# Folding the closing join into the second expert loop, and regrouping one step of the second attention

## The chip, the cores and the metric

One core of one Trainium2 chip runs the whole program in one launch. The metric is the device time of one execution in microseconds (us), as the median of several runs. The kernel before takes 3060.81 us (three runs, 3060.34 to 3061.3).

## The reference

Two layers over 16 sequences of 512 tokens with 128 features (8192 tokens). In each layer:

```
xn = layernorm(x)
s  = attention(xn)               # layer 1: projected by cproj at its end
g  = silu(mixture_of_experts(xn))
x  = x + s * g
```

Layer 0 has plain attention with 16 heads. Layer 1 has causal latent attention with 16 heads of 32 latent features. The mixture sends each token to 2 of 8 experts (128 to 512 to 128 features); all tokens also go through one shared expert, which layer 1 adds at a tenth of its size:

```
out  = sum over the two chosen experts of weight * (silu(x W1 + b1) W2 + b2)
out += 0.1 * (silu(x Ws1 + bs1) Ws2 + bs2)
y    = y @ cproj_w.T + cproj_b   # the last lines of the second attention
```

All arithmetic is in float32.

## The kernel before

The program is a row of stages. Each stage is a block in which every engine runs its own instruction stream, and the streams meet at semaphores. The stages are: constants, prepare, attention 0, experts 0, `head` (joins layer 0 and normalizes again), `attend_latent` (second attention, with the routing of tokens in it), experts 1, `combine`. Between stages the results lie in HBM.

**Second attention** (`attend_latent`, L1857). It works through 64 units: 16 sequences by 4 groups of 4 heads. A unit has four steps, `kb` = 0 to 3, one for each block of 128 keys. Because the mask is causal, step `kb` has 512 - 128 `kb` columns of queries, so steps 2 and 3 are the narrow ones. In each step TensorE (PE) makes scores (`scores`, L2352, 3 PSUM banks in turn), ScalarE (ACT) takes their exponential (`weigh`, L2150), GpSimd (POOL) zeroes what the mask forbids (L2138), and two steps later (`LAG = 2`) PE multiplies with the values (`with_v`, L2425). Between these lie row maxima for units ahead (`for_maxima`, drained by VectorE, DVE), projections for units ahead (`project`, `make_q`) and transposes. The order on each engine is written out by hand in its `step` function. The PSUM bank of `make_q` comes free when ACT has finished the exponential of step 2's first scores.

Transfers: in step 0 SP loads 128 rows of `xn` twice into `tile_rows` (L2054, two copies, one for each scatter by POOL) and then issues the 12 transfers of `place` (L2041). In step 2 SP loads values (L2028). ACT issues at the end of its step 1, after it has copied the last unit's output to `o` (L2207), two transfers of the row maxima `mT` into the next unit's queries (L2214) and then three transfers of `x_parts` (L2224), which the next unit's projections `z` and `zr` (L2403) read.

**Experts** (`experts`, L880). 104 tiles of 256 rows, 72 of them routed and 32 of the shared expert. For tile t PE transposes the rows of tile t+1 (L998), multiplies up for t (L1007) and down for t-1 (L1018); ACT applies silu; DVE copies the transposed rows to `xT` (L1094) and takes the product out of PSUM (`leave`, L1106 to L1117). POOL scatters routed rows to HBM (`routed`, L1042), ACT stores shared rows (`shared`, L1057). SP loads rows four tiles ahead (L970, L975) and weights (L979, L981, L986).

**`combine`** (L1137) runs behind experts 1. For each of 16 sequences SP loads five tensors of 256 KB (L1175: `x`, `s`, `shared` and the two halves of `routed`). PE transposes `s` (L1203) and multiplies it with `cprojT` (L1217). DVE makes two additions and a copy (L1229, L1231, L1234), ACT a silu (L1187), DVE bias, product and the last addition (L1242, L1245, L1247), and ACT stores the result (L1189).

Of the kernel before, what the change touches and what calls it, by code (L numbers as in the profile page):

```python
# [23 lines left out]
F32 = mybir.dt.float32  # L24
# [855 lines left out]
def experts(nc, L, next_layer, w):  # L880
# [7 lines left out]
    with ExitStack() as ctx:  # L888
# [8 lines left out]
        xT = sb(f"c{l}_xT", [P, 2, SLOTS])  # L897
# [10 lines left out]
            S("turned"), S("xT"), S("h_mm"), S("h"), S("y_mm"), S("y"))  # L908
        if next_layer:
# [14 lines left out]
        def each_tile(eng, step):  # L924

            def turn(shared):
                def body(tt):
                    for i in range(N):
                        step(tt, i, shared)
                return body  # L930
            turn(False)(0)
            with eng.Fori(1, ROUTED_TURNS) as tt:
                turn(False)(tt)

            turn(True)(ROUTED_TURNS)
# [3 lines left out]
            turn(True)(TURNS - 1)  # L939

# [11 lines left out]
        with nc.Block() as block:  # L952
            @block.sync
            def _(sp):
                def step(tt, i, shared):
# [5 lines left out]
                    first_shared = isinstance(tt, int) and tt == ROUTED_TURNS  # L961
                    if shared and l == 0 and not first_shared:
# [5 lines left out]
                    if shared:  # L968
                        src = shared_in[bass.ds(t - ROUTED, 1)]
                        sp.dma_start(rows[:, i, :, 0:P], src.rearrange("o p a n -> (o p) a n")  # L970
                                     ).then_inc(rows_in[i], 16)
                        if not first_shared:
                            return
# [15 lines left out]
                each_tile(sp, step)  # L989

            @block.tensor
            def _(pe):
                def turn(tt, i):
# [3 lines left out]
                    for a in range(HALVES):  # L997
                        mm = pe.transpose(ps_x[:, a * P:(a + 1) * P], rows[:, i, a, 0:P], w["ident"][:, :])  # L998
                    mm.then_inc(turned, 1)

                def go_up(tt, i, shared):
# [4 lines left out]
                    for j in range(FB):  # L1006
                        mm = pe.matmul(ps_h[s][:, j * SLOTS:(j + 1) * SLOTS], up[:, i, j * P:(j + 1) * P], xT[:, s, :],  # L1007
# [13 lines left out]

                def step(tt, i, shared):
                    nt, ni = follow(tt, i, 1)
                    if inside(N * nt + ni, ETILES):
                        turn(nt, ni)
                    go_up(tt, i, shared)
                    before = follow(tt, i, -1)
# [3 lines left out]
                turn(0, 0)  # L1031
# [4 lines left out]
            def _(pool):  # L1036
# [11 lines left out]
                loop(pool, ROUTED_TURNS, body)  # L1048
                for i in range(N):
# [3 lines left out]
            def _(act):  # L1053
# [6 lines left out]
                def step(tt, i, shared):  # L1060
# [11 lines left out]

                    before = follow(tt, i, -1)
# [4 lines left out]
                store(TURNS - 1, N - 1)  # L1078
                for i in range(N):
                    act.wait_ge(shared_out[i], 16 * (SHARED // N))  # L1080

            @block.vector
            def _(dve):
                def turn(tt, i, shared):
# [9 lines left out]
                    dve.tensor_copy(xT[:, i % 2, :], ps_x[:, 0:SLOTS]).then_inc(xT_done, 1)  # L1094

                def leave(tt, i, before, shared):
# [4 lines left out]
                    if before is not None:  # L1101
# [6 lines left out]
                    if l == 1:  # L1108
                        dve.tensor_tensor(y[:, i], made, b2[:, i, :].unsqueeze(1).to_broadcast([P, HALVES, P]),
                                          ALU.add).then_inc(biased, 1)  # L1110
                        dve.wait_ge(biased, t + 1)
                    if shared:
                        dve.tensor_scalar(y[:, i], y[:, i], 0.1, None, ALU.mult).then_inc(y_done, 1)
# [6 lines left out]

                def step(tt, i, shared):
# [13 lines left out]


def combine(nc, L, w):  # L1137

    with ExitStack() as ctx:
        sb, psum, sem = alloc(nc, ctx)  # L1140
        S = lambda name: L.semaphore(f"e_{name}")
        N = 4
        TURNS = BATCH // N
        x, s_in, shared, first, second = (
            sb(f"e_{n}", [P, N, TPB, P]) for n in ("x", "s", "shared", "first", "second"))
        ffn, silu, out, sT = (sb(f"e_{n}", [P, N, TPB, P]) for n in ("ffn", "silu", "out", "sT"))
        ps_t = [psum(f"e_ps_t{i}") for i in range(N)]
        ps_s = [psum(f"e_ps_s{i}") for i in range(N)]
        batch_in = [S(f"batch_in{i}") for i in range(N)]
        out_out = [S(f"out_out{i}") for i in range(N)]  # L1150
        summed, gated, stored, partial, product, biased = (
            S("summed"), S("gated"), S("stored"), S("partial"), S("product"), S("biased"))
        turned, sT_done, s_mm = S("turned"), S("sT"), S("s_mm")
        view = lambda a: a.rearrange("(b t p) n -> b p t n", t=TPB, p=P)
        loads = [(x, L.x_in), (s_in, L.s), (shared, L.shared), (first, L.routed[0:TOKENS, :]),
                 (second, L.routed[TOKENS:2 * TOKENS, :])]
        LOADS = len(loads)

        def each_batch(eng, step):

            def body(bb):
                for i in range(N):
                    step(bb, i)
            loop(eng, TURNS, body)

        with nc.Block() as block:
            @block.sync
            def _(sp):
                def step(bb, i):
                    b = N * bb + i  # L1170

                    wait(sp, stored, b - N + 1)
                    wait(sp, turned, b - N + 1)
                    for dst, src in loads:
                        sp.dma_start(dst[:, i], view(src)[bass.ds(b, 1)].rearrange("o p t n -> (o p) t n")  # L1175
                                     ).then_inc(batch_in[i], 16)

                each_batch(sp, step)

            @block.scalar  # L1180
            def _(act):
                def step(bb, i):
                    b = N * bb + i
                    act.wait_ge(summed, b + 1)

                    wait(act, stored, b - N + 1)
                    act.activation(silu[:, i], ffn[:, i], ACT.Silu).then_inc(gated, 1)  # L1187
                    act.wait_ge(stored, b + 1)
                    act.dma_start(view(L.x_out)[bass.ds(b, 1)].rearrange("o p t n -> (o p) t n"), out[:, i]  # L1189
                                  ).then_inc(out_out[i], 16)  # L1190

                each_batch(act, step)
                for i in range(N):
                    act.wait_ge(out_out[i], 16 * TURNS)

            @block.tensor
            def _(pe):
                def turn(bb, i):
                    b = N * bb + i
                    pe.wait_ge(batch_in[i], 16 * LOADS * (bb + 1))  # L1200
                    wait(pe, sT_done, b - N + 1)
                    for t in range(TPB):
                        mm = pe.transpose(ps_t[i][:, t * P:(t + 1) * P], s_in[:, i, t], w["ident"][:, :])  # L1203
                    mm.then_inc(turned, 1)

                def step(bb, i):

                    b = N * bb + i
                    if isinstance(bb, int) and bb == 0 and i == 0:
                        turn(0, 0)  # L1210
                    if not (isinstance(bb, int) and bb == TURNS - 1 and i == N - 1):
                        turn(bb + (i + 1) // N, (i + 1) % N)
                    pe.wait_ge(sT_done, b + 1)
                    wait(pe, stored, b - N + 1)
                    for t in range(TPB):
                        columns = ps_s[i][:, t * P:(t + 1) * P]
                        mm = pe.matmul(columns, sT[:, i, t], w["cprojT"][:, :], start=True, stop=True)  # L1217
                    mm.then_inc(s_mm, 1)

                each_batch(pe, step)  # L1220

            @block.vector
            def _(dve):
                def add_up(bb, i):

                    b = N * bb + i
                    dve.wait_ge(batch_in[i], 16 * LOADS * (bb + 1))
                    wait(dve, gated, b - N + 1)
                    dve.tensor_tensor(ffn[:, i], first[:, i], second[:, i], ALU.add).then_inc(partial, 1)  # L1229
                    dve.wait_ge(partial, b + 1)  # L1230
                    dve.tensor_tensor(ffn[:, i], ffn[:, i], shared[:, i], ALU.add).then_inc(summed, 1)  # L1231
                    dve.wait_ge(turned, b + 1)
                    wait(dve, s_mm, b - N + 1)
                    dve.tensor_copy(sT[:, i].rearrange("p t n -> p (t n)"), ps_t[i][:, :]).then_inc(sT_done, 1)  # L1234

# [1401 lines left out]
```

## Time and profile before

| what | value |
|---|---|
| median of three runs | 3060.81 us |
| the profiled execution's own time | 3063.33 us |
| its span, first to last instruction | 3061.5 us |
| mean granted TensorE clock | 0.935 of full speed |
| busy, share of span: PE, DVE, ACT, POOL | 87%, 63%, 47%, 39% |

The profile is one execution. Busy shares are means over stages with different limits, so each stage is read by itself. "Idle before" an instruction comes with what released it. [...]

### The profile page before, as it was taken

Reading aid. Unit: us, or ns where it says so; the run is one execution under the profiler, and the core shown is the slowest. Engines: PE = TensorE matmul, PEld = TensorE weight load, DVE = VectorE, ACT = ScalarE, POOL = GpSimd, SP = SyncE. Lnnn points to the kernel's source line nnn. Section 1 sums busy time; section 2 is a strip of 40 time slices with the busy share of each in tenths; the row PEclk is TensorE's granted clock in tenths of the full one; section 3 lists DMA queues with packets and bytes.
Section 4 is the critical chain, followed back from the end, with each engine's and each line's share of the span. In section 5 each row is a group of like instructions: output and inputs, shape, how many; then the busy total and the mean of one; then the engine's idle time right before and its main releaser. Section 6 shows DMA issues by size and latency. Waiting matters only on the chain. (4 is left out here: it accounts for less than half of the span.)

```text
span 3061.5 us, 62739 instructions
## 1 busy us (share of the span) xinstructions
PE 2650.9 (87%) x15822; PEld 1815.2 (59%) x15822; DVE 1942.8 (63%) x4723; ACT 1429.7 (47%) x2253; POOL 1192.2 (39%) x1686
## 2 busy tenths in 40 slices
PE   3649999999999959999673899999999998999984
PEld 2425555554555459999662455555555555999974
DVE  2678888888888613322275777777777773333327
ACT  0316666666666612222261355666666564444431
POOL 1031221122112135550011677877777773555100
PEclk9969999999999979999855899999999999999996
DMA  6844344444444266662492777777777774777439
GB/s 223 265 90 72 68 72 71 74 69 68 75 72 72 52 250 211 213 208 90 110 309 77 174 180 176 178 181 177 178 180 183 176 177 131 229 230 225 122 97 278
DMA packets 518972, 465.58 MB, mean 152 GB/s; under 512 B 120336, under 2 KB 378224, under 8 KB 516592
## 3 DMA queue, kind: packets, MB, share of 16 engines
q1 hardware_dynamic: 453584, 370.19, 50.2%
q10 hardware_dynamic: 45312, 38.82, 5.3%
q0 software_dynamic: 20000, 55.68, 5.1%
q8 instruction: 33, 0.54, 0.1%
q14 instruction: 43, 0.35, 0.0%
HBM read 221.14 MB, written 115.41 MB: 110 GB/s over the span
## 5 line engine op out<-in xcount | busy, mean ns | idle before, releaser
L1539 DVE TENSOR_REDUCE d_maxima<-d_ps_m 128x1 f32<-128x512 f32 x1024 | 676.2, 688 | 102.7 <-PE d_ps_m L1612 93.4
L1504 ACT ACTIVATE d_probs<-d_ps_s 128x1024 f32<-128x1024 f32 x512 | 503.7, 1022 | 369.3 <-PE d_ps_s L1593 369.3
L2158 ACT ACTIVATE d_probs<-d_ps_s 128x512 f32<-128x512 f32 (+1 forms) x704 | 370.5, 557 | 313.1 <-PE d_ps_m L2390 155.4
L1612 PE MATMUL d_ps_m<-d_k,d_q 96*128 96x512 f32 x1024 | 397.5, 432 | 19.6 <-DVE d_ps_o L1520 19.1
L1018 PEld LDWEIGHTS c_ps_y<-c_down,c_hT 128*128 128x128 f32 x3328 | 405.6, 192 | 11.0
L1018 PE MATMUL c_ps_y<-c_down,c_hT 128*128 128x128 f32 x3328 | 406.3, 275 | 0.0
L1007 PE MATMUL c_ps_h<-c_xT,c_up 128*128 128x256 f32 x1664 | 400.1, 384 | 0.0
L1472 POOL DMA_INDIRECT slots_in<-d_rows,d_index x128 | 124.0, 969 | 690.7 <-DMA d_rows<-xn 631.7
L1042 POOL DMA_INDIRECT routed<-c_y,c_tags x288 | 277.3, 963 | 289.3 <-DVE c_y L1117 214.5
L2256 DVE CUSTOM_DVE_ANT_0 d_masked<-d_ps_m,mask 128x384 f32<-128x384 f32 (+1 forms) x512 | 302.7, 621 | 131.6 <-PE d_ps_m L2390 129.9
L1612 PEld LDWEIGHTS d_ps_m<-d_k,d_q 96*128 96x128 f32 x1024 | 196.0, 192 | 275.7 <-DVE d_maxima L1539 220.9
L1593 PE MATMUL d_ps_s<-d_q,d_k 98*128 98x512 f32 x1024 | 333.0, 407 | 0.0
L1007 PEld LDWEIGHTS c_ps_h<-c_xT,c_up 128*128 128x128 f32 x1664 | 304.4, 193 | 33.7
L1628 PE MATMUL d_ps_o<-d_probs,d_v 128*9 128x512 f32 x2048 | 267.7, 594 | 33.6 <-ACT d_o L1513 33.0
L2390 PE MATMUL d_ps_m<-d_qk 96*128 96x128 f32 (+3 forms) x1024 | 288.6, 364 | 0.7 <-DVE d_k_mixed L2270 0.4
L2365 PE MATMUL d_ps_s<-d_qk 98*128 98x512 f32 (+3 forms) x1024 | 287.1, 353 | 0.4 <-ACT d_probs L2158 0.3
L1070 ACT ACTIVATE c_hT<-c_ps_h,c_up 128x256 f32<-128x256 f32 x416 | 163.0, 474 | 227.2 <-PE c_ps_h L1007 227.2
L1065 ACT ACTIVATE c_hT<-c_ps_h 128x1024 f32<-128x1024 f32 x104 | 106.4, 1023 | 313.6 <-PE c_ps_h L1007 313.6
L2390 PEld LDWEIGHTS d_ps_m<-d_qk 96*128 96x128 f32 x1024 | 172.7, 192 | 127.1 <-DVE d_maxima L2256 69.2
L1593 PEld LDWEIGHTS d_ps_s<-d_q,d_k 98*128 98x128 f32 x1024 | 185.4, 191 | 38.1 <-ACT d_probs L1504 2.2
L2365 PEld LDWEIGHTS d_ps_s<-d_qk 98*128 98x128 f32 x1024 | 172.0, 190 | 53.3 <-issue 47.2
L2435 PE MATMUL d_ps_o<-d_probs,d_v 128*9 128x512 f32 (+3 forms) x2048 | 185.8, 435 | 17.0 <-ACT d_o L2207 16.9
(294 smaller groups left out, 3464.5 us busy)
## 6 DMA issues: line engine op xcount, KB each, us to landing
d_qk<-d_parts SPq DMA_DIRECT2D x768, 128.0 KB
c_down<-in_down SPq DMA_DIRECT2D x152, 256.0 KB
d_x<-d_x_parts ACTq DMA_DIRECT2D x192, 128.0 KB
c_up<-in_up SPq DMA_DIRECT2D x76, 258.0 KB
c_up<-in_up SPq DMA_DIRECT2D x76, 256.0 KB
c_rows<-slots_in SPq DMA_DIRECT2D x144, 132.0 KB, 2.6
d_q<-q SPq DMA_DIRECT2D x128, 128.0 KB
d_rows<-xn SPq DMA_DIRECT2D x256, 64.0 KB, 2.5
```

Source lines behind the costliest of these rows:

```text
L1007: mm = pe.matmul(ps_h[s][:, j * SLOTS:(j + 1) * SLOTS], up[:, i, j * P:(j + 1) * P], xT[:, s, :], start=True, stop=True)
L1018: mm = pe.matmul(out, hT[:, s, j, a * P:(a + 1) * P], down[:, i, j, :], start=(j == 0), stop=(j == FB - 1))
L1042: pool.indirect_dma_start(L.routed, bass.IndirectOffsetOnAxis(ap=tags[:, i, a, 0:1].bitcast(I32), axis=0), y[:, i, a, :], None).then_inc(r ...
L1504: act.activation(probs[:, offset % PROBS, 2 * pair:2 * pair + 2, 0:wide], pair_scores(kb, pair), ACT.Exp, scale=L.scale).then_inc(exps, 1)
L1539: dve.tensor_reduce(maxima[:, h, qb:qb + 1], ps_m[r][:, :], AX.X, ALU.max).then_inc(drained, 1)
L1593: mm = pe.matmul(out_ps, k[g][0:M_ROW + 2, h, kb * P:(kb + 1) * P], q[g][0:M_ROW + 2, h, first(kb):SEQ], start=True, stop=True)
L1612: mm = pe.matmul(bank[:, 0:wide], q[g][0:M_ROW, h, qb * P:(qb + 1) * P], k[g][0:M_ROW, h, 0:wide], start=True, stop=True)
L1628: mm = pe.matmul(ps_o[32 * h:32 * h + VC, first(kb):SEQ], v[:, g, kb, h, :], probs[:, offset % PROBS, h, 0:SEQ - first(kb)], start=(kb == ...
L2158: act.activation(probs[kb][:, i * heads:(i + 1) * heads, :], ps_s[r][:, 0:heads * wide].rearrange("p (h n) -> p h n", h=heads), ACT.Exp, s ...
L2256: dve.tensor_tensor_reduce(masked_scores[:, item(b, offset, i)[1], 0:width(qb)], bank[:, 0:width(qb)], w["mask"][:, SEQ - width(qb):SEQ], ...
L2365: mm = pe.matmul(ps_s[r][:, j * wide:(j + 1) * wide], k[g][0:M_ROW + 2, h, kb * P:(kb + 1) * P], q[g][0:M_ROW + 2, h, first(kb):SEQ], star ...
L2390: mm = pe.matmul(bank[:, j * wide:(j + 1) * wide], q[g][0:M_ROW, h, qb * P:(qb + 1) * P], k[g][0:M_ROW, h, 0:wide], start=qb >= 2, stop=j ...
```

## The change

1. `combine` is gone. In layer 1 the shared part of `experts` does its work, tile by tile: SP also loads `s`, `x` and the two halves of `routed` for the tile; PE also transposes `s` into the same PSUM bank (the copy to `xT` becomes 512 columns wide) and multiplies with `cprojT` (`project_s`); POOL adds the two halves (`add_routed`); DVE adds the bias to the projected `s` (`add_bias`), scales and adds the shared rows in one instruction, and multiplies by the gate (`multiply`); ACT makes the gate (`open_gate`) and stores the result (`store_joined`); POOL makes the last addition (`join`). The shared rows no longer go to HBM. The first loads of routed halves wait until all scatters have landed. The last routed turn is taken out of the loop, in both layers.
2. In the second attention `with_v` of the last unit's step 2 moves from PE's step 0 to its step 1, ahead of that of step 3.
3. The two `mT` transfers move from ACT to SP, into SP's step 1 behind `place`. The three `x_parts` transfers stay on ACT and move from the end of its step 1 to the end of its step 2.
4. The two loads of `tile_rows` become one, whose source is read twice.

```diff
@@ experts, SP
+                def load_tile(q, i):
...
+                    if isinstance(q, int) and q == 0 and i == 0:
+                        for j in range(N):
+                            sp.wait_ge(routed_out[j], 32 * ROUTED_TURNS)
+                    k = N * q + i
+                    wait(sp, stored, k - N + 1)
+                    for dst, src in ((x_old, x_view), (first, first_view), (second, second_view)):
+                        sp.dma_start(dst[:, i], src[bass.ds(k, 1)].rearrange("o p a n -> (o p) a n")
+                                     ).then_inc(tile_in[i], 16)
...
+                    if shared and last:
+                        q, k = shared_turn(tt), N * shared_turn(tt) + i
+                        wait(sp, turned, t - N + 1)
+                        sp.dma_start(s_old[:, i], s_view[bass.ds(k, 1)].rearrange("o p a n -> (o p) a n")
+                                     ).then_inc(s_in[i], 16)
...
+                        if last:
+                            load_tile(*follow(shared_turn(tt), i, -3))
@@ experts, PE
+                    if joins(tt, shared):
+                        pe.wait_ge(s_in[i], 16 * (shared_turn(tt) + 1))
+                        for a in range(HALVES):
+                            mm = pe.transpose(ps_x[:, SLOTS + a * P:SLOTS + (a + 1) * P], s_old[:, i, a],
+                                              w["ident"][:, :])
...
+                def project_s(tt, i):
+
+                    k = N * shared_turn(tt) + i
+                    wait(pe, s_biased, k)
+                    for a in range(HALVES):
+                        at = SLOTS + a * P
+                        mm = pe.matmul(ps_s[:, a * P:(a + 1) * P], xT[:, i % 2, at:at + P], w["cprojT"][:, :],
+                                       start=True, stop=True)
+                    mm.then_inc(s_mm, 1)
...
                     go_up(tt, i, shared)
+                    if shared and last:
+                        project_s(tt, i)
@@ experts, POOL
+                def add_routed(q, i):
...
+                    pool.wait_ge(tile_in[i], 16 * LOADS * (q + 1))
+                    pool.tensor_tensor(first[:, i], first[:, i], second[:, i], ALU.add).then_inc(added, 1)
...
+                def join(q, i):
...
+                    carried(pool, (product, 1), (product, k + 1), (out_out[i], 16 * q))
+                    pool.tensor_tensor(joined[:, i], made_s[:, i], x_old[:, i], ALU.add).then_inc(stored, 1)
@@ experts, ACT
+                    if shared and last:
+                        open_gate(*follow(shared_turn(tt), i, -2))
+                        store_joined(*follow(shared_turn(tt), i, -4))
+                        return
@@ experts, DVE
                     if shared:
-                        dve.tensor_scalar(y[:, i], y[:, i], 0.1, None, ALU.mult).then_inc(y_done, 1)
+                        k = N * shared_turn(tt) + i
+                        dve.wait_ge(added, k + 1)
+                        dve.scalar_tensor_tensor(first[:, i], y[:, i], 0.1, first[:, i], ALU.mult, ALU.add
+                                                 ).then_inc(summed, 1)
...
+                    if shared and last:
+                        add_bias(tt, i)
...
+                    if shared and last:
+                        multiply(*follow(shared_turn(tt), i, -3))
@@ attend_latent, SP
-                        for c in range(2):
-                            sp.dma_start(tile_rows[:, g % 2, c, 0:P],
-                                         xn_view[bass.ds(u, 1)].rearrange("o p n -> (o p) n")
-                                         ).then_inc(row_in[g % 2], 16)
+                        sp.dma_start(tile_rows[:, g % 2, :, 0:P],
+                                     xn_view[bass.ds(u, 1)].rearrange("o p n -> (o p) n").unsqueeze(1).to_broadcast(
+                                         [P, 2, P])).then_inc(row_in[g % 2], 16)
...
+                    if kb == 1 and inside(u + 1, UNITS):
+                        mg = unit_at(b, offset, 1)[1]
+
+                        sp.wait_ge(drained, item(b, offset - 1, "turn")[0] + 1)
+                        for part in range(2):
+                            dst = q[mg][M_ROW + part:M_ROW + part + 1, :, :].bitcast(F32)
+                            sp.dma_start(dst.rearrange("part h (t n) -> part (h t) n", n=P), mT[:, mg % 2, part, :]
+                                         ).then_inc(m_in[mg], 16)
@@ attend_latent, ACT
-                    if kb == 1 and inside(u + 1, UNITS):
...
-                            act.dma_start(dst.rearrange("part h (t n) -> part (h t) n", n=P), mT[:, mg % 2, part, :]
-                                         ).then_inc(m_in[mg], 16)
                     xb, xg, xu = unit_at(b, offset, 6)
-                    if kb == 1 and inside(xu, UNITS):
+                    if kb == 2 and inside(xu, UNITS):
@@ attend_latent, PE
                         scores(b, offset, 2)
-                        with_v(b, offset - LAG)
                         scores(b, offset, 3)
...
                         project_x(b, offset, "k8")
+                        with_v(b, offset - LAG - 1)
                         with_v(b, offset - LAG)
@@ build
-        combine(nc, layers[-1], w)
```

## Rows read from the trace of the kernel before

**Rows 1.** Page, the chain that ended last, by line.
```profile
SPq L1175 2%; DMA e_second<-routed 1%; PE e_ps_s L1217 0%; PE e_ps_t L1203 0%; DVE e_out L1245 0%; DVE e_out L1247 0%; DVE e_out L1242 0%; ACT e_silu L1187 0%; ACTq L1189 0%; SPq L60 0%; SPq L82 0%; DVE e_sT L1234 0%; DVEq L1240 0%; ACTq L60 0%
```

**Rows 2.** Windows: length, busy PE, PEld, DVE, ACT, POOL; PEclk, DMA share, GB/s.
```profile
1950.00:2200.00 250.00, 235.66 (x1476) 137.93 (x1477) 197.21 (x513) 152.32 (x293) 196.95 (x271) 1.00 0.78 180
2853.00:2967.00 114.00, 113.92 (x797) 107.47 (x795) 32.47 (x92) 47.10 (x121) 0.51 (x1) 1.00 0.23 69
2967.00:3061.00 94.00, 40.14 (x192) 35.48 (x192) 64.71 (x98) 10.08 (x16) 0.00 (x0) 0.63 1.01 270
```

**Rows 3.** Timeline of PE, second attention: start, duration, instruction, [idle before].
```profile
2028.03 1.04 PE L2435 MATMUL d_ps_o<-d_probs,d_v 128*9 128x512 f32 x8 [0.24 <-ACT d_o L2207]
...
2031.47 1.13 PE L2423 MATMUL d_ps_s<-d_z_mixed,wqk 128*128 128x512 f32 x2 [0.48 <-ACT d_probs L2158]
...
2033.85 0.62 PE L2365 MATMUL d_ps_s<-d_qk 98*128 98x512 f32 x2
...
2046.77 0.63 PE L2365 MATMUL d_ps_s<-d_qk 98*128 98x512 f32 x2
```

**Rows 4.** Timeline of ACT in the same unit.
```profile
2027.25 0.58 ACTq L2214 DMA_DIRECT2D d_qk<-d_mT  x1
2027.39 0.59 ACT L2207 ACTIVATE d_o<-d_ps_o 128x512 f32<-128x512 f32 x1
...
2028.67 1.96 ACTq L2224 DMA_DIRECT2D d_x<-d_x_parts  x3
2030.82 1.58 ACT L2158 ACTIVATE d_probs<-d_ps_s 128x512 f32<-128x512 f32 x3 [2.84 <-PE d_ps_m L2390]
```

**Rows 5.** Waits of PE, 1690 to 2560: total, times, longest.
```profile
PE d_ps_s L2423 <- ACT d_probs L2158: 29.3, 57, 1.4
PE d_ps_o L2435 <- ACT d_o L2207: 16.9, 63, 0.7
```

**Rows 6.** Timeline of POOL: one and the same instruction in three following units.
```profile
2019.72 1.28 POOL L2124 TENSOR_TENSOR d_k_sum<-d_k_mixed 128x512 f32<-128x512 f32 x1
...
2033.89 1.29 POOL L2124 TENSOR_TENSOR d_k_sum<-d_k_mixed 128x512 f32<-128x512 f32 x1
...
2045.67 1.29 POOL L2124 TENSOR_TENSOR d_k_sum<-d_k_mixed 128x512 f32<-128x512 f32 x1
```

**Rows 7.** Timeline of SP's queue: the transfers of one unit's `place`.
```profile
2031.31 7.68 SPq L2041 DMA_DIRECT2D d_qk<-d_parts  x12
```

**Rows 8.** Timeline of PE, one tile of the shared expert in layer 1.
```profile
2856.83 0.38 PE L998 MATMUL c_ps_x<-ident,c_rows 128*128 128x128 f32 x2
2857.05 1.89 PE L1007 MATMUL c_ps_h<-c_xT,c_up 128*128 128x256 f32 x8
2858.78 1.95 PE L1018 MATMUL c_ps_y<-c_down,c_hT 128*128 128x128 f32 x16
2860.56 0.38 PE L998 MATMUL c_ps_x<-ident,c_rows 128*128 128x128 f32 x2
```

**Rows 9.** Timeline around the last routed tile: SP's queue, DVE, POOL.
```profile
2847.23 0.39 SPq L970 DMA_DIRECT2D c_rows<-xn  x1
...
2849.57 0.42 DVE L1109 TENSOR_TENSOR c_y<-c_ps_y,c_b 128x256 f32<-128x256 f32 x1 [2.46 <-PE c_ps_y L1018]
...
2852.54 0.96 POOL L1042 DMA_INDIRECT routed<-c_y,c_tags  x1 [0.30 <-issue]
```

**Rows 10.** Timeline: PE's last products of the experts, ACT's last store.
```profile
2963.04 3.87 PE L1018 MATMUL c_ps_y<-c_down,c_hT 128*128 128x128 f32 x32
...
3058.72 0.38 ACTq L1189 DMA_DIRECT2D out<-e_out  x1
```

**Rows 11.** Issues of transfers: times, KB each, median us from issue to landing.
```profile
c_rows<-xn SPq DMA_DIRECT2D x64, 128.0 KB, 2.3
...
routed<-c_y,c_tags POOLq DMA_INDIRECT x288, 2.8
...
e_second<-routed SPq DMA_DIRECT2D x16, 256.0 KB, 5.6
```

More of the change, by code:

```diff
@@ L908, in experts @@
             S("turned"), S("xT"), S("h_mm"), S("h"), S("y_mm"), S("y"))
+        if last:
+            x_old, s_old, first, second, gate, made_s, joined = (
+                sb(f"c{l}_{n}", [P, N, HALVES, P]) for n in ("x", "s", "first", "second", "gate", "made_s", "joined"))
+            ps_s = psum(f"c{l}_ps_s")
+            s_in = [S(f"s_in{i}") for i in range(N)]
+            tile_in = [S(f"tile_in{i}") for i in range(N)]
+            out_out = shared_out
+            added, summed, gated, s_mm, s_biased, product, stored = (
+                S("added"), S("summed"), S("gated"), S("s_mm"), S("s_biased"), S("product"), S("stored"))
+            tiles = lambda ap: ap.rearrange("(t a p) n -> t p a n", a=HALVES, p=P)
+            x_view, s_view, out_view = tiles(L.x_in), tiles(L.s), tiles(L.x_out)
+            first_view, second_view = tiles(L.routed[0:TOKENS, :]), tiles(L.routed[TOKENS:2 * TOKENS, :])
+            LOADS = 3
         if next_layer:
@@ L931, in each_tile @@
             turn(False)(0)
-            with eng.Fori(1, ROUTED_TURNS) as tt:
+            with eng.Fori(1, ROUTED_TURNS - 1) as tt:
                 turn(False)(tt)
+            turn(False)(ROUTED_TURNS - 1)
             turn(True)(ROUTED_TURNS)
@@ L939, in each_tile, with shared_turn, joins @@
             turn(True)(TURNS - 1)
+        def shared_turn(tt):
+            return tt - ROUTED_TURNS
+        def joins(tt, shared):
+            return last and (shared or isinstance(tt, int) and tt >= ROUTED_TURNS)
         def weights_of(tt, shared):
@@ L989, in _, with turn @@
                 each_tile(sp, step)
+                if last:
+                    for i in range(1, N):
+                        load_tile(SHARED // N - 1, i)
             @block.tensor
             def _(pe):
-                def turn(tt, i):
+                def turn(tt, i, shared):
                     t = N * tt + i
@@ L1029, in step @@
                         go_down(*before)
-                turn(0, 0)
+                turn(0, 0, False)
                 each_tile(pe, step)
@@ L1093, in turn @@
                     wait(dve, h_mm, t - 1)
-                    dve.tensor_copy(xT[:, i % 2, :], ps_x[:, 0:SLOTS]).then_inc(xT_done, 1)
+                    wide = TURNED if joins(tt, shared) else SLOTS
+                    if joins(tt, shared):
+                        wait(dve, s_mm, N * shared_turn(tt) + i - 1)
+                    dve.tensor_copy(xT[:, i % 2, 0:wide], ps_x[:, 0:wide]).then_inc(xT_done, 1)
                 def leave(tt, i, before, shared):
@@ L1100, in leave @@
                     dve.wait_ge(y_mm, t + 1)
-                    if before is not None:
+                    if before is not None and not (last and before):
                         wait_for_output(dve, tt - 1, i, before)
@@ L1134, in _ @@
                 leave(TURNS - 1, N - 1, True, True)
[L1137 to L1234, printed above, removed]
-                def finish(bb, i):
-                    b = N * bb + i
-                    dve.wait_ge(gated, b + 1)
-                    wait(dve, out_out[i], 16 * bb)
-                    dve.wait_ge(s_mm, b + 1)
-                    s = ps_s[i][:, :].rearrange("p (t n) -> p t n", n=P)
-                    dve.tensor_tensor(out[:, i], s, w["bs1"][:, :].unsqueeze(1).to_broadcast([P, TPB, P]),
-                                      ALU.add).then_inc(biased, 1)
-                    dve.wait_ge(biased, b + 1)
-                    dve.tensor_tensor(out[:, i], out[:, i], silu[:, i], ALU.mult).then_inc(product, 1)
-                    dve.wait_ge(product, b + 1)
-                    dve.tensor_tensor(out[:, i], out[:, i], x[:, i], ALU.add).then_inc(stored, 1)
-                def step(bb, i):
-                    if isinstance(bb, int) and bb == 0 and i == 0:
-                        add_up(0, 0)
-                    if not (isinstance(bb, int) and bb == TURNS - 1 and i == N - 1):
-                        add_up(bb + (i + 1) // N, (i + 1) % N)
-                    finish(bb, i)
-                each_batch(dve, step)
@@ L1259, in attend @@
+                if last:
+                    for i in range(1, N):
+                        multiply(SHARED // N - 1, i)
 def attend(nc, L, w):
```

77 lines of the change are left out of this document (63 added, 14 removed).

## The prediction

> **What bounds the kernel now.** Two stages change, and they have different limits, so after the page I read the windows of each stage, then the timelines of single units and tiles, then the waits.
>
> The chain of the page ends in `combine`, and its largest link is SP's issuing of loads [rows 1]. The windows show why: from 2967 us to the end the DMA engines are fully busy (1.01, 270 GB/s) while PE is idle more than half the time at a mean granted clock of 0.63. In the 114 us before, in the shared part of the experts, it is the other way round: PE is busy 113.92 us, DVE 32.47, ACT 47.10, POOL almost nothing, and DMA 0.23 [rows 2]. One stage has what the other lacks.
>
> In the second attention PE is busy 235.66 of 250 us and POOL 196.95, DMA 0.78 [rows 2]. PE's timeline of one unit shows two regular holes: 0.24 us before the value products of step 0, and 0.48 us before `make_q` (L2423), both released by ACT [rows 3]. The list of waits gives their sums: 29.3 us in 57 waits and 16.9 us in 63 [rows 5].
>
> Why is ACT late? Its timeline in the same unit answers: after the copy to `o`, which ends at 2027.98, ACT does no exponential until 2030.82, though the scores lie ready; in between it issues two `mT` and three `x_parts` transfers, the three alone 1.96 us [rows 4]. `make_q` waits for the first exponential behind them. The five issues are thus on PE's path once per unit.
>
> **The attention, part by part.** Taking the two `mT` issues off ACT, and moving the three `x_parts` issues behind the exponentials of step 2, lets the first of these start at about 2028.0, when `o` is copied, instead of 2030.82. It takes about 0.55 us (three take 1.58 [rows 4]) and ends near 2028.5. PE reaches `make_q` at 2031.47 - 0.48 = 2030.99 [rows 3]. So the hole closes with 2.4 us to spare, in 57 units: 57 x 0.48 = 27.4 us (29.3 in the list of waits has a longer first one in it). I take -27.4. The 0.24 us before the value products stays: ACT's copy to `o` waits there for the last products and for an exponential whose scores PE makes just before, and that order is untouched. If it vanished too, 16.9 us more would go [rows 5]; that is the lower end.
>
> What is late next? POOL is the candidate. From one unit's L2124 to the next it needs 14.17 us where it also splits the next sequence's rows, and 11.78 us in a unit without [rows 6]: four units take 14.17 + 3 x 11.78 = 49.5 us. PE's unit is 12.92 us [rows 3] and becomes 12.44, so four take at least 49.8 us. POOL still fits, barely; and moving the value products of step 2 from step 0 to step 1 gives POOL's masking for them some 3 us more. The products themselves cost what they did; they leave step 0 and enter step 1, nothing is added.
>
> The `mT` transfers on SP stand behind the 12 of `place`, which in this unit end at 2031.31 + 7.68 = 2038.99 [rows 7]. Two issues at about 0.6 us, as on ACT [rows 4], end at 2040.2. Landing is between 2.3 us (a load with the engines nearly free) and 5.6 us (with them full) [rows 11]: 2042.5 to 2045.8. They are needed by the next unit's first scores at 2046.77 - 0.48 = 2046.3 [rows 3]. Hidden, at worst by 0.5 us. SP has what is queued behind them, the loads of values and rows for later units; one load of `xn` for two saves it about as much as one issue. I take both at nothing.
>
> One rule of the Trainium skill speaks against this part. "DMA: Bandwidth & Descriptors", section "Issuing engines are not separate DMA queues", says that all issuers feed the same 16 DMA engines, so another issuer saves only sequencer time, usually small beside the transfer. By the rule the move is worth about nothing and the sum is the join's alone; the trace does not agree here: the sequencer's time is the 2.84 us that ACT is idle [rows 4], and PE waits for it.
>
> **The joined loop, part by part.** What goes: everything from the end of PE's last product, 2963.04 + 3.87 = 2966.91, to the end of the span, 3061.5 [rows 10]: 94.6 us.
>
> What comes back on PE, which bounds this loop at 2860.56 - 2856.83 = 3.73 us per tile: two transposes take 2857.05 - 2856.83 = 0.22 us; eight products of 128 columns take 2860.56 - 2858.78 = 1.78 us, 0.2225 each [rows 8]. Two more transposes and two more products: 0.22 + 0.445 = 0.665 us per tile, 32 x 0.665 = 21.3 us; the tile becomes 4.4 us. The granted clock is 1.00 there now [rows 2] and PE gets no idler.
>
> What hides the rest: DVE gains a copy twice as wide, a bias addition, a product and a dearer scaling, about 1.3 us going by 0.42 for 256 columns [rows 9], on 32.47/30.6 = 1.1 us per tile now [rows 2]: 2.4 of 4.4. POOL gets two additions of 256 columns, half of 1.28 each [rows 6]: 1.3. ACT gets one silu of about half a microsecond on 1.5. SP issues five loads of 0.39 [rows 9]: 2.0. DMA: 786 KB per 4.4 us is 179 GB/s, below the 270 that `combine` reaches [rows 2].
>
> The longest loop between engines: `multiply` of tile k-3 (about 1.3 us into the following step), `join` 0.64, three issues 1.2, landing 2.3, `add_routed` of tile k+1 0.64 = 6.1 us later, and DVE asks for it nearly two steps, 8.4 us less some tenths, later. It fits with 2 us to spare at a landing of 2.3 us, and not at 5.6.
>
> The seam: SP now waits for the last scatter. The last routed product is out at about 2849.5, the last scatter starts at 2852.54 [rows 9] and lands 2.8 us later [rows 11]: 5.8 us. Then three issues (1.2), landing (2.3), POOL's addition (0.64): 10 us. DVE asks for that sum after one step of 4.4 us; PE runs on for a second (8.8 us) and then needs DVE's next copy at 10 + 1.1. That is 2.3 us of PE, up to 5.6 with the slower landing; the next rows and weights queue behind the same loads. I take 3.5, range 0 to 7.
>
> The tail, after PE's last product: bias 0.42, sum 0.42, gate 0.4, product 0.42, two or three joins at 0.64, then from the last store's issue to the end as now, 3061.5 - 3058.72 = 2.8 [rows 10]: 6.1 us.
>
> Join: -94.6 + 21.3 + 3.5 + 6.1 = -63.7 us. The peeled routed turn adds instructions but no work; the first and last turns stand outside the loop already and PE's pitch across that border is 3.73 as elsewhere: nothing.
>
> **Sum.** -27.4 - 63.7 = -91.1 us on the profiled span of 3061.5; the profiled execution took 3063.33, 2.5 us over the median, and I take the difference from the median: 3060.8 - 91.1 = 2969.7, say 2970.
>
> **The rivals.**
>
> *The attention gains nothing.* The hole at `make_q` is filled by another wait: POOL, whose pace leaves only 0.3 us over four units in the bound above, or the DMA engines at 0.78. For it: POOL's row with no idle time through a long unit. Against it: ACT's idle 2.84 us is released by nothing but its own issues. Then only the join counts: 3060.8 - 63.7 = 2997. The section of the skill named above leads to the same time. Chance 0.10.
>
> *The joined loop is paced by its loads.* If loads land in 5.6 us, as in `combine`, the loop above is 9.4 us, and with issues of 0.8 us 10.6; two steps must hold it, so the tile takes 4.7 to 5.3 us instead of 4.4: 10 to 29 us more, 2980 to 2999. For it: six transfers per tile in place of two. Against it: 179 GB/s is two thirds of what saturates. Chance 0.11. With the first rival as well, up to 3026; 0.02.
>
> *Slower than before: `mT` late on SP.* Place: the first scores of each unit, which wait for `mT` behind `place`. It eats the whole gain if `mT` comes 91/59 = 1.5 us after it is asked for in each unit, that is 7.6 us after its issue (2046.3 + 1.5 - 2040.2), above the slowest landing of [rows 11]. Then 3061 or more. For it: it queues behind 1.5 MB. Against it: the engines' mean share of 0.78 leaves them time to drain. Chance 0.03.
>
> **How the numbers follow.** My forecast has 0.74. Range 2950 to 3000: below it the 16.9 us hole and the whole seam would have to go; above it two rivals together. What a measurement of this kernel can tell from no change is about 0.2%, 6 us; every case but the last two is far beyond it: faster 0.95, same 0.02, slower 0.03.
>
> **What the changed profile would show.** Right: no wait of L2423 for ACT; the unit at 12.4 us; ACT's step-2 exponentials right behind the copy to `o`; shared tiles 4.4 us apart with PE busy throughout; one hole of 2 to 6 us near the first shared tiles; the end of the span some 6 us after PE's last product. Wrong: a wait of L2423 or of the value products for POOL, scores waiting for `mT`, DVE's sums waiting for POOL's additions in every tile, or shared tiles at 4.7 us and more.

## The result, and the profile after

The changed kernel takes 2950.4 us (median; 2947.4 to 2951.7) beside 3061.1 us for the kernel before on the same chip: ratio 0.9637, 95% interval 0.9621 to 0.9654, some 110 us less. The forecast was 91 us less, 2970; the gain is larger, and the time lies at the low edge of the range (on the forecast's base, 3060.8 x 0.9637 = 2949.7, just below it). The profiled span is 2948.6 us (before 3061.5).

The two spans, cut at the same instructions: up to the second attention's first scores 0.7 us are gone; from these to the start of the last value products ("the stage" below) 837.1 us became 782.1 (-55.0); from there to the end 498.6 became 441.4 (-57.2). In three other profiles of the same attention code (`k1_attention`, `k8_seam`, `k11_after_again`, below) the stage took 778.8 to 782.7 us, so 3 or 4 us between two profiles of it mean nothing. The forecast had -27.4 and -63.7.

Windows of the kernel after, columns as in [rows 2]:

```profile
1950.00:2200.00 250.00, 243.88 (x1596) 153.52 (x1595) 210.63 (x558) 159.75 (x318) 213.62 (x295) 1.00 0.82 194
2805.00:2809.00 4.00, 0.68 (x7) 0.48 (x5) 1.69 (x4) 0.47 (x2) 0.72 (x1) 0.89 0.91 270
2809.00:2814.00 5.00, 4.95 (x15) 4.23 (x16) 1.03 (x2) 0.38 (x2) 0.72 (x1) 0.50 0.79 219
...
2820.00:2935.00 115.00, 115.00 (x841) 109.64 (x840) 57.44 (x130) 49.25 (x132) 36.88 (x52) 1.00 0.61 176
```

In the attention PE does 1596 instructions in 250 us in place of 1476, and POOL is busy 213.62 us, 85%. The rest of POOL's time is not free: ahead of each of its scatters to `slots_in` it stands idle for 0.87 us (0.87 to 0.97 in every profile, before and after), whatever is named as the releaser. That is 40 times in the window, 34.8 us, and 213.6 + 34.8 = 248.4 of 250. In the joined loop PE is never idle: the final stage's work now runs beside it.

PE's timeline of one unit after, to be read beside [rows 3] (L2390 scores, L2460 value products, L2415 maxima, L2448 `make_q`):

```profile
1998.97 0.63 PE L2390 MATMUL d_ps_s<-d_qk 98*128 98x512 f32 x2
...
2002.99 0.34 PE L2390 MATMUL d_ps_s<-d_qk 98*128 98x384 f32 x1
2003.17 0.39 PE L2428 MATMUL d_ps_m<-d_x,wrk 96*128 96x512 f32 x1
2003.49 0.84 PE L2460 MATMUL d_ps_o<-d_probs,d_v 128*9 128x256 f32 x16
2004.26 0.67 PE L2390 MATMUL d_ps_s<-d_qk 98*128 98x384 f32 x3
...
2005.77 1.04 PE L2460 MATMUL d_ps_o<-d_probs,d_v 128*9 128x512 f32 x8 [0.25 <-ACT d_o L2240]
...
2008.04 0.68 PE L2415 MATMUL d_ps_m<-d_qk 96*128 96x512 f32 x2
2008.56 1.02 PE L2448 MATMUL d_ps_s<-d_z_mixed,wqk 128*128 128x512 f32 x2
2009.01 0.80 PE L2415 MATMUL d_ps_m<-d_qk 96*128 96x512 f32 x1
2009.74 0.83 PE L2460 MATMUL d_ps_o<-d_probs,d_v 128*9 128x384 f32 x8
2010.51 0.50 PE L2415 MATMUL d_ps_m<-d_qk 96*128 96x512 f32 x1
2010.84 0.63 PE L2390 MATMUL d_ps_s<-d_qk 98*128 98x512 f32 x2
```

The unit takes 2010.84 - 1998.97 = 11.87 us; it was 12.92, and 12.44 was forecast. The hole ahead of `make_q` is gone. The sixteen value products of two widths (steps 2 and 3) stand in one run. The hole of 0.25 us ahead of step 0's products is still there.

ACT's timeline of that unit, beside [rows 4] (ACTq and SPq are the issuing of transfers by ACT and SP):

```profile
2005.12 0.59 ACT L2240 ACTIVATE d_o<-d_ps_o 128x512 f32<-128x512 f32 x1
2005.60 0.60 ACT L2191 ACTIVATE d_probs<-d_ps_s 128x512 f32<-128x512 f32 x1
2005.73 0.59 ACTq L2249 DMA_DIRECT2D d_x<-d_x_parts  x1
2006.08 0.62 ACT L2191 ACTIVATE d_probs<-d_ps_s 128x512 f32<-128x512 f32 x1
2006.35 1.31 ACTq L2249 DMA_DIRECT2D d_x<-d_x_parts  x2
```

The exponentials follow the copy to `o` at once. ACT computes while it issues: the exponential of 2006.08 to 2006.70 runs beside the issue begun at 2006.35, as in [rows 4] the copy to `o` (2027.39 to 2027.98) beside that of 2027.25 to 2027.83. What was late there was the work that stands behind the issues in ACT's order. PE's waits from 1690 to 2560, beside [rows 5]:

```profile
PE d_ps_o L2460 <- ACT d_o L2240: 16.1, 61, 0.7
...
PE d_ps_o L2460 <- POOL d_probs L2171: 2.1, 4, 0.8
PE d_ps_s L2390 <- DMA d_qk<-d_mT: 1.9, 1, 1.9
```

No wait of `make_q` for ACT is left. The scores wait once for `mT`, 1.9 us (in the experiments with `mT` on SP once or twice, 0.5 to 3.6 us in all): on SP it is as good as hidden.

The border of the routed and the shared tiles, on PE (L1044 and L1048 transposes, L1058 up, L1070 down products):

```profile
2803.72 1.95 PE L1070 MATMUL c_ps_y<-c_down,c_hT 128*128 128x128 f32 x16
2809.05 0.69 PE L1044 MATMUL c_ps_x<-ident,c_rows 128*128 128x128 f32 x2 [3.38 <-DMA c_rows<-xn]
...
2809.96 3.62 PE L1058 MATMUL c_ps_h<-c_xT,c_up 128*128 128x256 f32 x8
...
2816.35 0.38 PE L1044 MATMUL c_ps_x<-ident,c_rows 128*128 128x128 f32 x2
...
2820.75 0.38 PE L1044 MATMUL c_ps_x<-ident,c_rows 128*128 128x128 f32 x2
```

From 2816.35 on tiles stand 2820.75 - 2816.35 = 4.40 us apart, as forecast. Ahead of that PE is idle for 3.38 us, until the rows of a shared tile arrive; then its granted clock is 0.50 (1.2 of 2.4 GHz; window 2809:2814), and eight up products take 3.62 us in place of 1.89 [rows 8]. SP's queue shows why the rows are late:

```profile
2802.21 0.37 SPq L988 DMA_DIRECT2D c_x<-x  x1
...
2805.59 0.47 SPq L1011 DMA_DIRECT2D c_rows<-xn  x1
```

SP stands still for the last scatter until 2802.21, and the next rows are the eighth issue from there on.

The end, all engines (L1236 scaled sum, L1260 gated product, L1124 join, L1184 store):

```profile
2937.23 3.74 PE L1070 MATMUL c_ps_y<-c_down,c_hT 128*128 128x128 f32 x32
...
2942.08 0.42 DVE L1236 SCALAR_TENSOR_TENSOR c_first<-c_y,c_first 128x256 f32<-128x256 f32 x1 [0.65 <-POOL c_first L1118]
2942.42 1.62 DVE L1260 TENSOR_TENSOR c_made_s<-c_made_s,c_gate 128x256 f32<-128x256 f32 x3
...
2942.97 2.33 POOL L1124 TENSOR_TENSOR c_joined<-c_made_s,c_x 128x256 f32<-128x256 f32 x3 [1.00 <-DVE c_made_s L1260]
2943.79 1.92 ACTq L1184 DMA_DIRECT2D out<-c_joined  x3
```

PE ends at 2940.97, the span 7.6 us later.

### The profile page after: what moved, and what is told of

Its sections match the earlier page's. It is cut to its first block and busy times, and to the rows that moved or that the text cites. A ratio compares the mean times of both kernels' runs of the same rounds, so it can differ in the third digit from the quotient of the medians.

```text
span 2948.6 us, 62784 instructions
## 1 busy us (share of the span) xinstructions
PE 2609.3 (88%) x15822; PEld 1819.0 (62%) x15822; DVE 1905.1 (65%) x4691; ACT 1415.5 (48%) x2269; POOL 1236.8 (42%) x1750
## 5 line engine op out<-in xcount | busy, mean ns | idle before, releaser
L1070 PEld LDWEIGHTS c_ps_y<-c_down,c_hT 128*128 128x128 f32 x3328 | 403.4, 193 | 9.2
L1070 PE MATMUL c_ps_y<-c_down,c_hT 128*128 128x128 f32 x3328 | 406.3, 275 | 0.0
L1058 PE MATMUL c_ps_h<-c_xT,c_up 128*128 128x256 f32 x1664 | 402.6, 386 | 0.0
L1058 PEld LDWEIGHTS c_ps_h<-c_xT,c_up 128*128 128x128 f32 x1664 | 306.0, 194 | 34.3
L2415 PE MATMUL d_ps_m<-d_qk 96*128 96x128 f32 (+3 forms) x1024 | 288.6, 365 | 0.2
L2390 PE MATMUL d_ps_s<-d_qk 98*128 98x512 f32 (+3 forms) x1024 | 274.2, 349 | 2.8 <-DMA d_qk<-d_mT 1.9
L2415 PEld LDWEIGHTS d_ps_m<-d_qk 96*128 96x128 f32 x1024 | 173.9, 194 | 125.9 <-DVE d_maxima L2281 95.0
L2460 PE MATMUL d_ps_o<-d_probs,d_v 128*9 128x512 f32 (+3 forms) x2048 | 175.7, 437 | 18.1 <-ACT d_o L2240 16.1
L2390 PEld LDWEIGHTS d_ps_s<-d_qk 98*128 98x128 f32 x1024 | 169.5, 192 | 32.9 <-issue 13.6
```

Of the source, the lines that this page charges most:

```text
L1070: mm = pe.matmul(out, hT[:, s, j, a * P:(a + 1) * P], down[:, i, j, :], start=(j == 0), stop=(j == FB - 1))
L2390: mm = pe.matmul(ps_s[r][:, j * wide:(j + 1) * wide], k[g][0:M_ROW + 2, h, kb * P:(kb + 1) * P], q[g][0:M_ROW + 2, h, first(kb):SEQ], star ...
L2415: mm = pe.matmul(bank[:, j * wide:(j + 1) * wide], q[g][0:M_ROW, h, qb * P:(qb + 1) * P], k[g][0:M_ROW, h, 0:wide], start=qb >= 2, stop=j ...
```

## The experiments

**The halves apart.** `k1_attention` is the kernel before with the hunks of the diff that touch the second attention, `k2_join` with those of the experts and of the closing join.

> The attention half of the change alone (points 2 to 4), with the closing stage as before. Both theories: the gains of the two halves add. From the two traces the second attention became 55 us shorter, so 3006 us. If part of that came through the join (another start of the stage, another clock), less: the prediction's 27 us would give 3033.

Measured: 3004.8 us, ratio 0.9819 (0.9802 to 0.9837), some -55; the stage takes 778.8 us.

> The join alone (point 1), with the second attention as before. If the halves add: the 57 us that the traces show from the end of the attention to the end of the span, 3004 us, with the hole of 3.5 us and the slow clock behind it at the first shared tiles. The prediction's sum for the join was 64 us, 2997.

Measured: 3005.8 us, ratio 0.9826 (0.9810 to 0.9843), some -54. The halves add up (-109 beside -110), so the attention's surplus is its own.

**The grouping, undone and alone.** The attention's part has three edits: the issues moved on ACT and SP, the value products of step 2 moved from step 0 into step 1, and the two loads of `tile_rows` made one; no run takes the last by itself. `k3_ungrouped` takes the second out of the kernel after:

```diff
@@ step 0, between its scores
+                        with_v(b, offset - LAG)
...
@@ step 1, beside the run of step 3
-                        with_v(b, offset - LAG - 1)
```

> The whole change, but the value products of step 2 stay in step 0 (point 2 undone). Theory 'a run has a price': a run of value products costs about 0.3 us besides its columns, and joining two runs saves that once per unit, so this one is 64 x 0.3 = 19 us slower than the changed kernel, about 2969 us. Rival 'ACT is free': all of the unit's 1.05 us come from taking issues off ACT, and where the products stand is worth nothing: 2950 us.

Measured: 2963.9 us, ratio 0.9681 (0.9665 to 0.9697), 13.5 us slower than the kernel after; in the profile the stage takes 801.3 us (+19.2) and the unit 12.20. That profile is of the slowest of its four executions, 2974.2 us, so the 19.2 may be some us too large.

`k4_grouped_only` makes the same edit, the other way round, in the kernel before, and nothing else:

```diff
@@ step 0, between its scores
-                        with_v(b, offset - LAG)
...
@@ step 1, beside the run of step 3
+                        with_v(b, offset - LAG - 1)
```

> The kernel before with point 2 alone: the value products of step 2 behind those of step 3's turn in step 1, all transfers as before. 'A run has a price': 19 us faster than before, 3042 us, with the hole at make_q still there. 'ACT is free': no change, 3061 us.

Measured: 3043.6 us, ratio 0.9952 (0.9937 to 0.9967), -16; the stage 818.5 us (-18.6). Its waits of PE:

```profile
PE d_ps_s L2423 <- ACT d_probs L2158: 28.1, 57, 1.0
```

The `make_q` hole is as it was, so the 18.6 us did not come through ACT's issues: the sum had this edit at nothing.

**Adjacent, or only later?** `k7_apart` keeps both runs in step 1 of the kernel after, but not side by side:

```diff
@@ step 1, ahead of its third scores
+                        with_v(b, offset - LAG - 1)
...
@@ step 1, beside the run of step 3
-                        with_v(b, offset - LAG - 1)
```

> The whole change, but inside PE's step 1 the two runs of value products stand apart: those of the last unit's step 2 ahead of the third scores, those of step 3 where they were. Theory 'a run has a price': two runs again, so 0.3 us per unit come back, about 2968 us, with the unit at 12.2 us. Rival 'the place in step 0 was bad' (there it held up scores and with them other engines): 2950 us and a unit of 11.9 us.

Measured: 2962.5 us, ratio 0.9677 (0.9661 to 0.9693), 12 us slower than the kernel after; the stage 797.2 us (+15.1), the unit 12.19. Its PE timeline:

```profile
2010.81 0.40 PE L2415 MATMUL d_ps_m<-d_qk 96*128 96x256 f32 x2
2011.14 0.62 PE L2460 MATMUL d_ps_o<-d_probs,d_v 128*9 128x256 f32 x8
2011.69 0.45 PE L2390 MATMUL d_ps_s<-d_qk 98*128 98x384 f32 x1
2011.97 0.40 PE L2428 MATMUL d_ps_m<-d_x,wrk 96*128 96x512 f32 x1
2012.30 0.41 PE L2460 MATMUL d_ps_o<-d_probs,d_v 128*9 128x128 f32 x8
2012.64 0.68 PE L2390 MATMUL d_ps_s<-d_qk 98*128 98x384 f32 x3
```

No idle time is printed, so read from start to start. The run of eight products of 256 columns takes 2011.69 - 2011.14 = 0.55 us, that of eight of 128 takes 0.34, and the instruction ahead of each starts 0.33 us earlier, where such an instruction otherwise takes 0.23: 0.65 and 0.44 with that. The joined run of the kernel after, eight of each, takes 2004.26 - 2003.49 = 0.77, with 0.09 ahead of it 0.86. The three lie on a line, 0.21 us for every 128 columns of each of the eight, and 0.23 once for each run; that last figure is an estimate from these rows. A single run of eight of 384 columns takes the same 0.77 us (2009.74 to 2010.51 in the kernel after) as the joined one of sixteen: the price goes by the run and its columns, not by the number of products. The rest stands behind the first run: the scores there take 0.28 (2011.69 to 2011.97), and 0.18 in the kernel after (2002.99 to 2003.17). Joining saves 0.23 and these 0.10 once per unit; the units differ by 0.32.

**Which of ACT's five issues counted?** `k5_mt_on_act` gives the two `mT` back to ACT's step 1 (with `x_parts` in step 2); `k6_x_step1` gives the three `x_parts` back (with `mT` on SP):

```diff
@@ k5_mt_on_act: from SP's step to ACT's, with the two transfers that follow
-                        sp.wait_ge(drained, item(b, offset - 1, "turn")[0] + 1)
+                        act.wait_ge(drained, item(b, offset - 1, "turn")[0] + 1)
...
@@ k6_x_step1
-                    if kb == 2 and inside(xu, UNITS):
+                    if kb == 1 and inside(xu, UNITS):
...
```

> The whole change, but the two mT transfers are issued by ACT again, at the end of its step 1; x_parts stay in step 2. Theory 'one set is enough': with only these two issues (1.2 us) ahead of the exponentials of step 2, the first of them ends some 1.7 us before PE reaches make_q, so the hole stays closed: 2950 us, no wait of make_q for ACT. Rival 'every issue counts': the gain was the sum of five issues, and 2 of 5 of it come back, 0.75 x 2/5 x 60 = 18 us: 2968 us.

Measured: 2955.6 us, ratio 0.9653 (0.9637 to 0.9669), +5 on the kernel after, with the intervals overlapping; no wait of `make_q`, and a unit of 11.87 us. Its stage takes 792.2 us, 10 more: two early units take about 17 us each, and PE waits four times for `x_parts`, 3.8 us; whether the order of the issues does that was not tried.

> The whole change, but the three x_parts transfers are issued at the end of ACT's step 1 again, with mT on SP. 'One set is enough': the three issues (1.96 us) still end before PE needs the exponential, 2950 us. 'Every issue counts': 3 of 5 of the gain come back, 27 us: 2977 us.

Measured: 2948.8 us, ratio 0.9636 (0.9620 to 0.9652), no difference; no wait of `make_q`. Moving either set closes the hole, so it was the issues that held ACT back, though [rows 4] name a matmul of PE as the releaser. The Trainium skill ("DMA: Bandwidth & Descriptors", "Issuing engines are not separate DMA queues") gives another issuer little worth. `k5_mt_on_act` agrees: all five stay on ACT, only the place of three changes, and the hole is gone. `k6_x_step1` does not: there another issuer for two of the five closes it alone.

**The seam.** `k8_seam` loads `x` and the two routed halves of a tile one tile later, so that the rows of the fifth shared tile go out before SP waits for the last scatter, and scales the sum one tile later:

```diff
-                            load_tile(*follow(shared_turn(tt), i, -3))
+                            load_tile(*follow(shared_turn(tt), i, -4))
...
-                        dve.wait_ge(added, k + 1)
-                        dve.scalar_tensor_tensor(first[:, i], y[:, i], 0.1, ...
+                        scale(*follow(shared_turn(tt), i, -2))
```

> The whole change, but SP asks for the routed halves of a tile one tile later (four tiles behind its rows instead of three), so that the rows of the fifth shared tile go out before SP waits for the last scatter; and DVE adds the routed sum one tile later, in an instruction of its own place. Theory 'the seam': PE's hole of 3.5 us at the fifth shared tile and the half-speed stretch behind it (2.9 us, granted clock 0.50) both go: 6 us faster than the changed kernel, about 2944 us. Rival: the hole is only moved, since SP's loads after the wait are what PE waits for at the next tile anyway: 2950 us, with a hole of the same size one or two tiles later.

Measured: 2944.9 us, ratio 0.9622 (0.9606 to 0.9639), about 5 us below the kernel after, with overlapping intervals. PE's windows over the seam:

```profile
2806.00:2812.00 6.00, 6.00 (x47) 5.77 (x46) 2.30 (x5) 3.19 (x9) 0.72 (x1) 1.00 0.73 213
2812.00:2820.00 8.00, 8.00 (x59) 7.59 (x59) 4.44 (x9) 3.06 (x9) 3.65 (x5) 1.00 0.73 214
```

Hole and low clock are gone. From the start of the last value products to the end it is 434.3 us, 7 less than in the kernel after.

**The hole that was left, and the best of both.** `k9_o_first` issues ACT's copy to `o` ahead of the last exponential of step 1; `k10_both` is that and `k8_seam`; `k11_after_again` is the kernel after beside them.

```diff
+                        if i == scores - 1:
+                            copy_o()
...
-                    if kb == LAG - 1 and inside(u - 1, UNITS):
...
-                        act.activation(o[:, :], ps_o[:, :], ACT.Copy).then_inc(o_copied, 1)
```

> The changed kernel, with ACT's copy to o issued ahead of the last exponential of its step instead of behind it. Theory: the 0.24 us hole ahead of the first value products of a step is ACT's order alone, so it goes; 61 holes of 16.1 us in all, the unit goes from 11.87 to about 11.6 us, the time from 2950 to about 2935 (2932 to 2942). Rival 1: POOL, busy 85% of the attention now, or the DMA engines become the bound, and the hole comes back as a wait for one of them: 2945 to 2952. Rival 2: the exponential that now comes later holds back POOL's masking and a value product: a hole of similar size elsewhere, 2948 to 2955.

Measured: 2947.5 us, ratio 0.9639 (0.9625 to 0.9652): nothing gained. PE's waits say where it went:

```profile
PE d_ps_o L2466 <- POOL d_probs L2171: 10.3, 26, 1.2
...
PE d_ps_s L2396 <- ACT d_probs L2191: 3.3, 9, 0.6
```

The 16.1 us for ACT are gone, and 10.3 us for POOL's masking (2.3 in the run beside it) and 3.3 for the delayed exponential stand in their place; the stage is 777.4 us beside 780.8, within the spread. The first rival came in, and the second in small part. POOL's pace shows it: the same instruction of POOL, four units apart, in the kernel after and in `k9_o_first`, and all that POOL waits for from 1950 to 2200 in `k9_o_first`.

```profile
1998.11 1.29 POOL L2157 TENSOR_TENSOR d_k_sum<-d_k_mixed 128x512 f32<-128x512 f32 x1
...
2047.39 1.29 POOL L2157 TENSOR_TENSOR d_k_sum<-d_k_mixed 128x512 f32<-128x512 f32 x1
```
```profile
1999.36 1.29 POOL L2157 TENSOR_TENSOR d_k_sum<-d_k_mixed 128x512 f32<-128x512 f32 x1
...
2048.62 1.29 POOL L2157 TENSOR_TENSOR d_k_sum<-d_k_mixed 128x512 f32<-128x512 f32 x1
```
```profile
POOL slots_in L2132 <- ACT d_probs L2191: 21.8, 25, 0.9
POOL slots_in L2132 <- ACT d_q_sum L2203: 13.0, 15, 0.9
```

Four units take 49.28 us before this edit and 49.26 with it, and the 40 waits are the 0.87 us ahead of each scatter. POOL has no time left, and PE waits for POOL in place of ACT.

> The changed kernel with both repairs: the seam's (second factor's loads four tiles ahead, the sums scaled two tiles later) and ACT's copy to o ahead of the last exponential. If the two stages are independent the gains add: 2950 - 5 - 15 = about 2930 us (2926 to 2938). Rival: the copy gains nothing, 2943 to 2947.

Measured: 2939.1 us, ratio 0.9610 (0.9596 to 0.9624): the seam's gain, and none from the copy. It has the lowest median of all, with an interval that overlaps that of `k8_seam`.

> The changed kernel as it is, on the same chip as the two above, so that they can be compared with it: 2950 us (2946 to 2955), ratio to the kernel before 0.962 to 0.966.

Measured: 2945.7 us, ratio 0.9637 (0.9624 to 0.9650). Its profile shows the seam once more: PE's timeline and a window there.

```profile
2807.30 0.44 PE L1044 MATMUL c_ps_x<-ident,c_rows 128*128 128x128 f32 x2 [3.23 <-DMA c_rows<-xn]
...
2807.79 1.89 PE L1058 MATMUL c_ps_h<-c_xT,c_up 128*128 128x256 f32 x8
```
```profile
2808.00:2813.00 5.00, 5.00 (x36) 4.73 (x35) 1.91 (x5) 1.87 (x5) 1.45 (x2) 1.00 0.81 232
```

The same program has the same hole, 3.23 us, but the granted clock stays at 1.00 and the up products take 1.89 us. From the start of the last value products to the end it takes 435.9 us, 62.7 below before, where the first profile had 57.2. Eight profiles have this hole, of 3.2 to 3.7 us: the granted clock fell to 0.50 behind it in six of them, and stayed at 1.00 here and in `k2_join`.

## Why the prediction was off, by its steps

- **ACT's issues cause the `make_q` hole, and moving them closes it: right.** With the grouping undone the stage is 837.1 - 801.3 = 35.8 us shorter than before, and the list of waits has no `make_q` for ACT; from `k4_grouped_only` to the kernel after it is 818.5 - 782.1 = 36.4. Both contain the one load of `tile_rows` too.
- **Its size, 57 x 0.48 = 27.4: too small, by 8 or 9.** The 0.48 of [rows 3] is counted from the modelled end of the matmul ahead. With nothing to wait for, the next one starts before that end: 2008.04 + 0.68 = 2008.72, and `make_q` starts at 2008.56. So 0.16 us of overlap was lost as well, and `make_q` itself was slower. In the kernel before, around the `make_q` of [rows 3]:

```profile
2030.30 0.69 PE L2390 MATMUL d_ps_m<-d_qk 96*128 96x512 f32 x2
...
2032.03 0.79 PE L2390 MATMUL d_ps_m<-d_qk 96*128 96x512 f32 x1
```

  From the maxima to `make_q` it was 1.17 us (2030.30 to 2031.47) and is 0.52; from `make_q` to the next instruction it was 0.56 and is 0.45. That makes 0.76 a unit, and 57 x 0.76 = 43. The stage shows some 36, because in its first eleven units, from `make_q` to `make_q`, `k4_grouped_only` and the kernel after differ by 0.6 us only; what takes the hole's place there stays open.
- **"The products themselves cost what they did ... nothing is added": this step failed.** Nothing was added, but a run of these products has a cost of its own, and two runs became one: in the stage 18.6 us alone, 19.2 when undone and 15.1 when only set apart; in the times 16, 13.5 and 12. This is most of the miss. [rows 3] showed none of it; runs of different lengths, read from start to start, would have.
- **The 0.24 us hole stays: right.** But the range's low end took 16.9 us for it as what its loss would give, and taking it away (`k9_o_first`) gave no time back, since POOL has none.
- **`mT` hidden on SP: right**, one wait of 1.9 us.
- **POOL fits, barely: right for the forecast's unit of 12.44, and used up at the 11.87 that came.** The prediction had 49.5 us of POOL for four units; they take 49.28, at POOL's pace. The first rival names this limit; it is met, but only behind the whole gain.
- **Tile of 4.40 us, PE its bound, loads in time: right.**
- **The seam at 3.5 us: right for the hole by luck, not for its way or for what follows.** The hole is 3.2 to 3.7 us, but by another way: not DVE's copy, but the next tile's rows behind SP's wait, which the prediction named only in passing. In six of eight profiles the granted clock then fell to 0.50; in the first that added eight up products 1.73 us longer and 1.2 more in their neighbours.
- **The tail at 6.1 us: 7.6.** One scaled sum waits for POOL's addition, the three last joins run one behind the other (2.33 us), and POOL's addition of 256 columns takes 0.72, not 0.64.
- **The join, -63.7:** -57.2 in one profile and -62.7 in the repeat. Of the 6.5 us missing in the first, about 3 are the clock at the seam, 1.5 the tail, and some 2 the routed tiles ahead of the shared ones, most of it among the first: the third took 4.6 us in place of 3.7 at a low granted clock, and in the repeat 3.7.
- **The rivals.** The attention gained twice what was forecast, the loop is paced by PE, and `mT` is not late: none came in with its time.

What stays open: why a run of value products costs its 0.23 us. In the rows of this stage the value products are the only ones whose stationary operand has 9 columns, and in its code the only ones with a tile position (`with_v`: `tile_position=(0, 32 * h)`, four heads in four strips). Whether either is the reason was not tried. Nor is it known what the 0.87 us ahead of each of POOL's scatters are.

## What to carry to other kernels

Read the cost of a hole, and of a group of matmuls, from start to start against the same pair of instructions without the hole: the printed idle time leaves out lost overlap. Here short runs of a different shape between others on PE cost something each; where two can stand side by side, try to join them, and price that. Before taking away a small regular wait, see which engine is next, and count its regular idle time with its work: POOL was 85% busy and had nothing left, and removing 16 us of waits for ACT gave back nothing that the times show.

## What the runs showed that was not expected

- A run of eight value products of 128 columns cost 0.44 us, of 256 columns 0.65, and both as one run 0.86: 0.23 us for being a run, and 0.10 more for the scores behind the first.
- Five issues in a row on ACT cost some 36 us; with either two or three of them left in that place, the hole was gone. The three, 1.96 us of issuing in [rows 4], were free in that place.
- A PE hole of 3.2 to 3.7 us was followed by a granted clock of 0.50 in six profiles and of 1.00 in two, one of each from the same program: some 3 us of difference.
- POOL, 85% busy in the attention, sets its pace: 0.87 us of idle time stand ahead of every scatter, POOL waits for next to nothing else, and four units take 49.2 to 49.3 us at best in the kernel after, `k1_attention`, `k6_x_step1`, `k9_o_first`, `k10_both` and `k11_after_again` alike.
